# Inverse transform along y with 128 stationary columns in place of two times 64

**Profile.** One profiled execution on the slowest core, in us unless ns is written; L12 is line 12 of the kernel. 1 busy time (PEld: TensorE's weight loads), 2 busy tenths in 40 slices (PEclk: granted clock), 3 DMA queues, 4 the chain that ended last, 5 costly groups with the idle time before them and its releaser, 6 DMA issues. The chain is left out here.

```text
span 5024.7 us, 195721 instructions
## 1 busy us (share of the span) xinstructions
PE 4225.0 (84%) x92010; PEld 1950.5 (39%) x92010; DVE 2918.1 (58%) x2761; ACT 3174.7 (63%) x2479; POOL 686.7 (14%) x230
## 2 busy tenths in 40 slices
PE   6778787888888888888888888888888888888788
PEld 2344444222344444222344444222344444322466
DVE  6787877221777776221777776221777777221366
ACT  5455465777656666877666566777656566777344
POOL 1111111000111111000111111000111111000133
PEclk8678788999788888999788888999778888988677
DMA  2434334100233333100233333100233333100321
GB/s 55 134 116 116 120 91 128 46 10 5 71 95 104 113 95 100 49 10 5 71 95 111 107 93 102 46 10 5 71 95 105 111 95 96 38 6 2 97 50 29
DMA packets 372450, 364.31 MB, mean 73 GB/s; under 512 B 240830, under 2 KB 307774, under 8 KB 370238
## 3 DMA queue, kind: packets, MB, share of 16 engines
q1 hardware_dynamic: 371646, 351.78, 24.5%
HBM read 244.73 MB, written 106.95 MB: 70 GB/s over the span
## 5 line engine op out<-in xcount | busy, mean ns | idle before, releaser
L829 POOL TENSOR_TENSOR xsq<-h 128x2048 f32<-128x2048 f32 x160 | 576.0, 3600 | 3988.6 <-ACT h L841 3988.6
L841 ACT ACTIVATE h<-ps,cb 128x2048 f32<-128x2048 f32 x320 | 631.6, 1974 | 514.6 <-PE ps L454 470.5
L688 DVE TENSOR_TENSOR h<-ps,h 128x1024 f32<-128x1024 f32 x640 | 738.2, 1215 | 226.7 <-PE ps L473 226.7
L858 ACT ACTIVATE h<-h,bet,gam 128x2048 f32<-128x2048 f32 x320 | 670.5, 2095 | 217.2 <-DVE h L688 217.2
L454 PEld LDWEIGHTS ps<-idft_y,zturn 28*64 28x64 f32 x32768 | 540.9, 193 | 382.7 <-issue 382.6
L454 PE MATMUL ps<-idft_y,zturn 28*64 28x64 f32 x32768 | 590.3, 298 | 66.3 <-issue 65.8
L578 PE MATMUL ps<-xsq,f 128*64 128x512 f32 x2048 | 502.2, 611 | 80.8 <-ACT hturn L897 55.8
L887 ACT ACTIVATE xsq<-ps,b 128x1024 f32<-128x1024 f32 x512 | 541.5, 1109 | 37.7 <-PE ps L566 36.9
L473 PE MATMUL ps<-rstd,selb 32*128 32x512 bf16 x1280 | 283.1, 472 | 299.0 <-DVE h L688 261.5
L741 DVE STREAM_TRANSPOSE zturn<-ps 128x1024 f32<-128x1024 f32 x256 | 319.8, 1249 | 348.4 <-PE ps L542 348.4
L765 DVE TENSOR_SCALAR tok<-ps,b 128x512 f32<-128x512 f32 x32 | 24.0, 751 | 700.2 <-PE ps L590 700.2
(11 more groups left out here) (151 smaller groups left out, 4730.6 us busy)
## 6 DMA issues: line engine op xcount, KB each, us to landing
mix_w<-scr_w SPq DMA_DIRECT2D x336, 384.0 KB, 4.3
scr_x<-xs SPq DMA_DIRECT2D x128, 288.0 KB, 3.7
xm<-scr_x SPq DMA_DIRECT2D x512, 72.0 KB, 2.2
scr_y<-ym SPq DMA_DIRECT2D x96, 384.0 KB, 4.7
yx<-scr_y SPq DMA_DIRECT2D x512, 72.0 KB
mix_w<-in_l_mix SPq DMA_DIRECT2D x48, 384.0 KB, 4.5
scr_w<-mix_w SPq DMA_DIRECT2D x48, 384.0 KB, 2.7
scr_p<-pos_s SPq DMA_DIRECT2D x8, 1024.0 KB, 3.9
```

The source lines that it names most:

```text
L688: v.tensor_tensor(hv, ps[:, 4 + 2 * (j % 2):6 + 2 * (j % 2), :], hv, ALU.mult).then_inc(z_done, 1)
L829: nc.gpsimd.tensor_tensor(sq, hv, hv, ALU.mult).then_inc(sq_half, 1)
L841: s.activation(h[b][:, g, :, w, :], ps[:, 0:4, :], ACT.Identity, bias=cb[:, k:k + 1]).then_inc(y_cp, 1)
L858: s.activation(hv, hv, ACT.Gelu if 0 < k < LAYERS else ACT.Identity, bias=bet[:, k:k + 1], scale=gam[:, k:k + 1]).then_inc(h_done, 1)
```

**Old kernel.**

| | before |
|---|---|
| median of the runs | 5022.4 us |
| the profiled execution's own time | 5026.5 us |
| its span in the profile | 5024.7 us |
| PE busy (matmuls) | 4225.0 us, 84% |
| PEld busy (weight loads) | 1950.5 us, 39% |
| VectorE busy | 2918.1 us, 58% |
| ScalarE busy | 3174.7 us, 63% |
| GpSimd busy | 686.7 us, 14% |
| mean granted TensorE clock | 0.844 |

**Task.**

```python
x_ft = jnp.fft.rfft2(x)
out_ft = jnp.zeros((b, w1.shape[1], h, w // 2 + 1), dtype=x_ft.dtype)
out_ft = out_ft.at[:, :, :M1, :M2].set(jnp.einsum('bixy,ioxy->boxy', x_ft[:, :, :M1, :M2], w1))
out_ft = out_ft.at[:, :, -M1:, :M2].set(jnp.einsum('bixy,ioxy->boxy', x_ft[:, :, -M1:, :M2], w2))
x1 = jnp.fft.irfft2(out_ft, s=(h, w))      # M1 = M2 = 12
...
h = x1 + x2                                # x2: pointwise convolution and bias
h = layer_norm(h, ln_g[i], ln_b[i])
if i < LAYERS - 1:
    h = gelu(h)
```

**Modification.**

`zt` gets another order: before, the 32 columns x of a turned block were innermost, so that the 64 stationary columns of one x were read with a stride of 32 elements; now x is outermost, and the 64 elements of one x lie side by side. The order of the x columns is interleaved by piece p in the constants, so that the two pieces' columns are neighbours, and one matmul takes both as 128 contiguous stationary columns and writes 128 PSUM partitions. `turn_z` writes its innermost run of 32 elements with a stride of 64 elements.

```diff
     for lay in range(2):
-        order = rows[lay].reshape(2, 2, 16).transpose(1, 0, 2).reshape(S)
+        order = rows[lay].reshape(2, 2, 16).transpose(1, 2, 0).reshape(S)
...
-    zt = sb("zturn", [P, 2, 2, 16, 32])
+    zt = sb("zturn", [P, 32, 2, 2, 16])
...
             for x in range(8):
                 for r in range(4):
-                    for p in range(2):
-                        rows = slice(32 * r, 32 * r + 28)
-                        m = mm(ps[64 * p:64 * p + 64, r, S * x:S * x + S],
-                               zt[rows, :, :, :, 16 * p + 8 * w + x].rearrange("p a b c -> p (a b c)"),
-                               idft_y[rows, :], start=False, stop=(x == 7))
+                    rows = slice(32 * r, 32 * r + 28)
+                    col = 2 * (8 * w + x)
+                    m = mm(ps[:, r, S * x:S * x + S], zt[rows, col:col + 2].rearrange("p x a b c -> p (x a b c)"),
+                           idft_y[rows, :], start=False, stop=(x == 7))
             m.then_inc(y_mm, 1)
...
-            v.transpose(zt[:, :, oh, :, :],
+            v.transpose(zt[:, :, :, oh, :].rearrange("p x i c -> p i c x"),
                         ps[:, 2:4, :].rearrange("p i (n c) -> p i c n", c=16)).then_inc(zt_done, 1)
```

**Predicted.** It took TensorE to bound the kernel only in stretches, alternating with VectorE. Savings of 30 us in 100 ordinary steps and 25 us in 28 after head groups gave 5022 - 55 = 4967 us; likeliest 4970, range 4915 to 5045 us.

**Outcome.** The edit cost 2.7% of the run time.

The changed kernel takes 5157.5 us (median of four runs, 5145 to 5182 us). The kernel before ran in 5020.9, 5022.4 and 5043.1 us, and once in 13644 us; without that run, far from all others, its median is 5022.4 us. The ratio is 1.027, with a 95% interval of 1.024 to 1.030. The changed kernel is slower, and outside the range forecast.

What follows compares the result with a forecast made beforehand.

Steps and rivals of the forecast that it cites:

- 17 ns looks like a price per pass, not per column: Inverse along y: 128 passes a half start about 17 ns apart; halving them should cut 2.12 us to about 1.1 us.
- the 0.2 us to be won ahead of each forward transform: Second half, ordinary step: the forward transform at 1524.94 also needs the turned h, ready at 1524.74, so 0.20 us can be won.
- the 0.9 us to be won by the first half in each of 28 steps behind a head group: Token matmuls start right behind the first half and TensorE goes straight on to the spread; about 0.9 us each, 25 us.
- I expect no change: Transpose filling zturn: 1249 ns for 1024 elements, already reading with a stride, should stay the same when writing with 256-byte stride.
- The opposite case in the prediction: Strided write doubles the transpose to 2.5 us, before the statistics; about 5130 us; slower by over 2% had chance 0.13.
- the spread starts 0.17 us behind the last statistic of VectorE: First half, ordinary step: the spread at 1517.47 also needs the statistic ending at 1517.30, so only 0.17 us can be won.

**Why the prediction was wrong.**

The prediction was 4970 us, in a range of 4915 to 5045; the kernel took 5157 us where the one before took 5022.

**Main cause: the second half of the inverse at 128 columns.** In 108 of 128 steps of the changed kernel this half lies wholly at half clock. There 64 contiguous passes (recorded matmuls, two for each fp32 matmul) with 128 columns take 3.70 us, where 128 contiguous passes with 64 columns take 2.26 us. The forward transform behind it waits for it: over the 100 ordinary steps (those with a forward transform behind the second half) it started 1.50 us after its input was ready, in the mean, and 0.26 us in the kernel before. Going from 64 to 128 columns in this half alone raised the time from 4970 to 5157 us (188 us) with the first half at 128, and from 5073 to 5278 us (205 us) with the first half at 64. The matmuls of this operation account for most of it: their busy time rose by 172 us, from 548.8 to 720.6 us, in the first of these pairs. The rest of the account isn't that simple: TensorE's time at half clock rose from 1595 to 2177 us, stages behind also lasted longer (the inverse along x by 39 us), and part of all this was hidden.

**The step that failed first: "17 ns looks like a price per pass, not per column".** The prediction took the start distance of 64-column passes for a fixed price and halved it with their number, to 1.1 us a half at full clock and perhaps 1.7 us at half clock. Measured were 2.02 and 3.70 us. So its terms failed too: the 0.2 us to be won ahead of each forward transform became a loss of 1.2 us, and the 0.9 us to be won by the first half in each of 28 steps behind a head group had only 0.1 us to come from (2.12 to 2.02 us). A pass of 64 contiguous columns costs 12.4 ns at full clock and 17.7 ns at half (1.59 and 2.26 us over 128 passes); one of 128 costs 31.6 and 58 ns. Double the columns cost 2.5 and 3.3 times as much. The old 16.6 ns held a third thing, the stride of the stationary read, which hid the difference: with the stride a 64-column half took 2.12 us at full and 2.32 us at half clock, nearly the same. The Trainium skill, in "TensorE: Matmul & The Clock Gate", section "LDWEIGHTS (loading the stationary operand)", has the time of a weight load grow with the columns and not with the depth. By that rule halving the matmuls and doubling the columns saves no load time; the trace agrees in direction, but the wide pass costs more than the twofold that the rule gives: 31.6 ns against 12.4.

Eight tiles of the array (four row groups, two column groups) were in use with 64 columns and four with 128. That the lost overlap makes a wide pass cost more than two narrow ones fits the numbers, but no run here separates it from the load itself.

**The transpose: "I expect no change".** It went from 1249 to 2040 ns, 203 us of VectorE in all. The prediction argued from a strided read at full speed to a strided write at full speed; the trace showed only the first. The opposite case in the prediction named this cost and the place where it bites, ahead of the statistics, but sized it at 1.25 us a step where it was 0.79. With the new layout and 64 columns the kernel took 5073 us, 36 us more than before, and that mixes two things. TensorE waited 46 us longer for VectorE ahead of the pointwise convolution (26.2 to 71.9 us). And the faster contiguous read took 90 us off the busy time of the inverse's matmuls (590.3 to 500.4 us). No run has the slow transpose with the old read, so what it costs by itself isn't shown. That the outcome came out near the 5130 us of that case is mostly luck: the greater part of the loss came from the second half.

**What it had right only in part, and what it overlooked: the first half.** The prediction read from one step that the spread starts 0.17 us behind the last statistic of VectorE, so that a shorter first half wins next to nothing. That holds for half of the ordinary steps: in the 50 in which the first half ran without a break, the median is 0.17 us. In the other 50 TensorE stood idle inside the first half with nothing to wait for that the profile shows, up to 3.3 us at a time, and the spread started a median of 2.64 us behind the statistic. Over the 100 steps the spread started 147 us behind the statistic in all before, and 24 us in the changed kernel. The 66 us of idle time stood in the row of this operation on the page before, and the sum didn't use it. On the new layout, making the first half of 64 matmuls one of 32 cut the idle time before these matmuls from 98 to 10 us, and that is most of the 104 us by which the kernel fell from 5073 to 4970 us. That 4970 us is also the time forecast for the whole change is chance; the gain came from a term that the forecast didn't have.

Fewer instructions are the gain of the wide matmul here, not faster passes. The instruction queue moved 725 packets of 16 KB before and 597 after, 128 fewer for 32768 instructions fewer. Each of the 60 idle times in the kernel before ended 1.2 to 1.6 us after such a packet landed, and so did each of the 67 with 64 columns on the new layout. This, and their going away with the instructions, shows them to be waits for instructions. The Trainium skill, in "Runtime: NRT & Kernel Launch", section "Instruction fetch mechanics", says that instructions are streamed in blocks of 16 KiB, 256 instructions, by DMA while the engine runs, at a cost mostly hidden. The trace agrees on the size of the blocks; the cost was not hidden here, as these idle times show. The number of instructions in the burst isn't all of it: in the kernel with the new layout and 64 columns in both halves, the second half, behind TensorE's waits between the spreads, had 8.7 us of such idle time where the first had 89.6.

The three steps between the runs are +36 us for layout and transpose, -104 us for 128 columns in the first half and +188 us for 128 columns in the second. They add up to 5157 - 5037 = 120 us by the way they are made, so the sum is no check. In its own series the change cost 5157 - 5022 = 135 us; the kernel before took 15 us more in the later series, and each step that uses the 5157 us is uncertain by about as much.

**What to carry to other kernels.**

Before merging small matmuls into wider ones, compare the price per stationary column and not per instruction, at the clock that the stretch really has; 64 wide passes cost 2.0 us at full clock and 3.7 us at half, in one and the same step. Change one stage at a time where a helper serves two: on the new layout the same edit gained 104 us in one half and lost 188 us in the other, and the kernel with it in the first half only runs in 4970 us, 1.4% under the one before. Read a margin from many steps and not from one: where one step showed 0.17 us, half of the steps had a median of 2.64 us. Idle time put down to "issue" on the bounding engine, inside a burst of tiny matmuls, is a term of the sum.

**What the runs showed of the hardware.**

- A 32 x 32 block transpose on VectorE that writes SBUF with a stride of 256 bytes takes 2.04 us for 1024 fp32 elements per partition, against 1.25 us with a contiguous write; both read PSUM with a stride.
- The stride of the stationary operand counts. For 64 columns of fp32, 128 bytes apart, a pass costs 16.6 ns against 12.4 ns contiguous at full clock; for 128 columns, 64 bytes apart, 58 ns against 31.6 ns. The strided price hardly changes with the clock (3.71 and 3.76 us a half for 128 columns). The Trainium skill, in "SBUF — State Buffer", section "Specifications (TRN2)", says that accesses which cross to a new 16-byte line pay a penalty; the slower strided reads agree.
- In the kernel before and in the changed one, TensorE's granted clock fell to half between the two halves of the inverse, where it waits between short spreads, in 102 and 108 of 128 steps. With 128 instead of 64 columns in the second half (the first at 128) the stretches at half clock became longer and not more: 1595 us in 198 against 2177 us in 197, mean clock 0.840 against 0.789.
- A burst of 64 fp32 matmuls (256 instructions with their weight loads, 2.1 us) was broken by idle time in 55 of 128 first halves, at most 3.3 us at once; each time it went on 1.2 to 1.6 us after a 16 KB packet of instructions had landed.
